# Mixture-of-experts block on one core: the down product of experts 0 to 6 computed transposed

## The chip, the core and the metric

One core of a Trainium2 chip runs the whole program. The metric is the device time of one execution in microseconds, as the device records it; the profile's span, from the first to the last instruction, is a little shorter. A core has TensorE (PE; its weight loads are shown as PEld), VectorE (DVE), ScalarE (ACT), GpSimd (POOL) and SyncE (SP, here only a DMA queue). Each engine works through its own instructions in order and waits on semaphores that others raise.

## The reference

2048 tokens (32 sequences of 64) of width 256 pass through a gated cross-attention and then through a top-1 mixture of 8 experts. Each expert has gate and up weights of 256x512 and down weights of 512x256. All is float32.

```python
def _L0_xattn_ref(hidden_states, memory_tokens, memory_mask):
    scores = jnp.einsum('bsd,bmd->bsm', hidden_states, memory_tokens) * scale
    scores = jnp.where(memory_mask[:, None, :], scores, neg_inf)
    attn = jax.nn.softmax(scores, axis=-1)
    readout = jnp.einsum('bsm,bmd->bsd', attn, memory_tokens)
    ...
def _L0_ffn_ref(hidden_states, router_w, gate_w, up_w, down_w):
    route = jax.nn.sigmoid(x @ router_w)
    max_ind = jnp.argmax(route, axis=1)
    max_prob = jnp.take_along_axis(route, max_ind[:, None], axis=1)
    for e in range(num_experts):
        mask = (max_ind == e)[:, None]
        h = jax.nn.silu(x @ gate_w[e]) * (x @ up_w[e])
        out = out + jnp.where(mask, h @ down_w[e], 0.0)
    out = out * max_prob
    ...
x = x + jnp.tanh(g_xattn[0]) * _L0_xattn_ref(_layernorm(x, axis=-1), ctx_2048, mask_BxS2_bk0)
x = x + jnp.tanh(g_ffn[0]) * _L0_ffn_ref(_layernorm(x, axis=-1), L0_ffn_router_w, L0_ffn_gate_w, L0_ffn_up_w, L0_ffn_down_w)
```

## The kernel before

The kernel has two phases. The first (to about 58 us) does the attention in pairs of 128-token tiles, the router, and a sort of the tokens by expert: each expert gets 288 slots (`CAP`), as three blocks of 128, 128 and 32 rows (`NB`, `ROWS`), and `slot_idx` says which token sits in which slot. The token rows with their normalisation factors go to a table in DRAM. This phase is not touched, but for one memset.

The second phase loops over the 8 experts. Products are made with nearly full float32 precision from three reduced-precision ones: every operand is split into a rounded part `_hi` and a remainder `_lo`, and hi*hi, lo*hi and hi*lo are accumulated. For an expert e:

- GpSimd gathers its 288 rows (`gather`, three indirect DMAs, one per block) into `xg`, which has 3 buffers, so `gather(e+3)` needs `output(e)` to be done. It scatters the results (`scatter(e)`, three indirect DMAs) behind `output(e)`, and the gathers of expert e+3 stand behind those scatters in its queue.
- ScalarE: `normalised(e, b)` makes `fx` of block b, `x_hi` rounds the transposed activations, `split_hi(e, m)` rounds the weights (m = 0 gate, 1 up, 2 down), `silu(n)` and `h_hi(n)` work on chunk n of the hidden activations. An expert has four chunks (`KI`) of 128 hidden units.
- VectorE: `split_lo(e, m)` makes the remainder of the weights, `x_lo` that of the activations, `product(n)` is silu(g) * u, `h_lo(n)` its remainder, `output(e)` multiplies the three blocks of the down product by the gate factor and adds the residual.
- TensorE: for each chunk c, `half` makes g(c), then u(c) (6 matmuls of 288 columns each, weights stationary); then `x_t(e+1)` transposes the next expert's activations into `pf_x` (6 transposes), and `down(e)` multiplies. In `down` the hidden activations `hT` are stationary (one load for each 128 slots) and 256 columns of down weights move: 4 chunks x 3 blocks x 3 = 36 matmuls. Its result in `pf_y` has slots on partitions, as `output` wants it.

There is no scheduler: each engine's order is the order of its code. `split_lo(e+1, 0)` and `split_hi(e+1, 0)` stand inside the last chunk of expert e; `x_lo(e+1)` and `split_lo(e+1, 1)`, `split_lo(e+1, 2)` close the expert. The weights have three buffers, so `split_hi(e, m)` waits for `down_done` of expert e-3.

Of the kernel before, what the change touches and what calls it, by code (L numbers as in the profile page):

```python
# [11 lines left out]
ACT = mybir.ActivationFunctionType  # L12
# [32 lines left out]
def gated_block(nc, x, ctx, ctx_t, mask, gates_in, router_w, gate_w, up_w, down_w, out):  # L45
# [34 lines left out]
    with ExitStack() as stack:  # L80
# [9 lines left out]
        def sems(*names):  # L90
# [19 lines left out]
        yo = sb("yo", [P, 2, NB, D])  # L110

# [121 lines left out]
            "hhi_ready", "hlo_ready", "down_done", "y_ready")  # L233
        (o_hot, o_slots, o_idx, o_expert, o_w, o_x, o_fx, o_fxT, o_xT, o_gu, o_silu, o_h, o_hT, o_hT_ready, o_down,
# [85 lines left out]
        def _(pool):  # L320
# [55 lines left out]
            pool.memset(hT_lo[:, :, CAP:WX].bitcast(F32), 0.0)  # L376
            pool.memset(row[:, :, ROWW - 1:ROWW], 0.0).then_inc(pads_ready, 1)
# [58 lines left out]
        def _(act):  # L436
# [109 lines left out]
            x_hi(0)  # L546
            for e in range(E):
                more = e + 1 < E
                for i in range(KI):
                    silu(KI * e + i)  # L550
                    if more and i < NB:
                        normalised(e + 1, i)
                    if more and i == NB:
                        split_hi(e + 1, 0)
                    h_hi(KI * e + i)
                if more:
                    x_hi(e + 1)
                    split_hi(e + 1, 1)
                    split_hi(e + 1, 2)
# [14 lines left out]
        def _(dve):  # L574
# [186 lines left out]
            def output(e):  # L761

                for b in range(NB):
                    if b != 1:
                        dve.wait_ge(down_done, 2 * e + (1, 2, 2)[b])
                    if b == 0:
                        wait(dve, stored[e % 2], 16 * NB * (e // 2))
                    n, r = ROWS[b], xg[:, e % 3, b, :]
                    dve.scalar_tensor_tensor(yo[0:n, e % 2, b, :], pf_y[0:n, b // 2, (b % 2) * D:(b % 2 + 1) * D],  # L769
                                             r[0:n, D + 2:D + 3], r[0:n, 0:D], ALU.mult, ALU.add).then_inc(y_ready, 1)  # L770
# [12 lines left out]
            for e in range(E):  # L783
                more = e + 1 < E
                if e > 0:
                    output(e - 1)
                for i in range(KI):
                    if more and i == KI - 1:
# [49 lines left out]
        def _(pe):  # L838
# [129 lines left out]

            def down(e):

                pe.wait_ge(wlo_ready, 3 * e + 3)
                wait(pe, y_ready, NB * e)
# [16 lines left out]
            for e in range(E):  # L989
                pe.wait_ge(xlo_ready, e + 1)  # L990
                for c in range(KI):
# [7 lines left out]
                    half(pf_u[n % 2], e, 1, c, u_done)  # L999
                if e + 1 < E:  # L1000
                    x_t(e + 1)
                down(e)
# [79 lines left out]
```

## Time and profile before

| what | value |
| --- | --- |
| time, median of 3 runs | 177.88 us (177.78 to 178.75) |
| the profiled execution: time | 179.5 us |
| its span | 177.8 us |
| matmul busy in the span | 142.5 us (80%) |
| weight loads busy | 129.9 us (73%) |
| VectorE busy | 116.3 us (65%) |
| ScalarE busy | 90.1 us (51%) |
| GpSimd busy | 69.1 us (39%) |

Matmuls overlap in the array, so a matmul's row lasts longer than the distance to the next one's start; the distance is what it costs. A row of a timeline gives start, length, line, operation, output <- inputs and shapes. "[0.51 <-ACT ...]" at its end is idle time of the engine before it and who ended it; without it the engine went on at once. Neighbours of one line are merged ("x3").

### The profile page before, as it was taken

What the parts mean: (1) busy time and instruction counts of PE and PEld (TensorE: products, weight loads), DVE (VectorE), ACT (ScalarE), POOL (GpSimd) and SP (SyncE); (2) the same over time, 40 slices, a digit from 0 to 9 for tenths busy, and PEclk for the clock granted to TensorE, in tenths of its full rate; (3) what the DMA queues carried; (4) which work ended last, traced back from release to release, by engine and by line L of the source; (5) the groups of instructions that cost most, each with busy time, mean ns of one, the idle gap of its engine ahead of it and who ended that gap; (6) DMA issues with size and microseconds to landing.
All of it is one profiled execution on the core that took longest, in us unless ns stands there. A gap on an engine that the chain in (4) does not pass through costs nothing.

```text
span 177.8 us, 2978 instructions
## 1 busy us (share of the span) xinstructions
PE 142.5 (80%) x988; PEld 129.9 (73%) x988; DVE 116.3 (65%) x318; ACT 90.1 (51%) x206; POOL 69.1 (39%) x96
## 2 busy tenths in 40 slices
PE   0799999994024902999999999999999999999700
PEld 0798998881012301999999999998999999989600
DVE  1654999879999901146858769668587686695300
ACT  2355677747050013366586567765865686645000
POOL 8881111122200677000175472681754726015050
PEclk9999999999655585589999999999999999999985
DMA  4982565599950493002455725835556311001020
GB/s 115 280 287 90 168 189 175 175 311 342 312 178 1 139 297 89 14 4 94 153 169 187 250 74 160 280 113 185 185 180 223 103 36 49 0 0 64 6 68 0
DMA packets 21877, 25.52 MB, mean 144 GB/s; under 512 B 2362, under 2 KB 16706, under 8 KB 21856
## 3 DMA queue, kind: packets, MB, share of 16 engines
q1 hardware_dynamic: 19360, 21.01, 36.6%
q0 software_dynamic: 2048, 4.23, 7.3%
q8 instruction: 10, 0.16, 0.4%
q14 instruction: 11, 0.09, 0.2%
q10 hardware_dynamic: 448, 0.02, 0.2%
HBM read 21.29 MB, written 4.49 MB: 145 GB/s over the span
## 4 chain that ended last, share of the span: by engine, by line
PE 73%; DVE 11%; DMA 6%; issue 3%; ACT 1%; POOL 1%; ACTq 1%; POOLq 0%; DVEq 0%
PE pf_y L982 6%; PE pf_y L980 6%; PE pf_y L981 6%; PE pf_g L964 6%; PE pf_u L964 6%; PE ps_s L869 6%; PE pf_g L965 5%; PE pf_g L966 5%; PE pf_u L965 5%; PE pf_u L966 5%; PE ps_w L854 4%; DMA xg<-rows_by_token,slot_idx 4%; PE ps_r L890 3%; PE pf_x L956 3%; PE ps_x L845 3%
## 5 line engine op out<-in xcount | busy, mean ns | idle before, releaser
L403 POOL DMA_INDIRECT out<-yo,slot_idx x24 | 23.3, 969 | 54.8 <-DVE yo L769 50.0
L393 POOL DMA_INDIRECT xg<-rows_by_token,slot_idx x24 | 27.9, 1162 | 17.4 <-issue 17.4
L739 DVE TENSOR_TENSOR w_lo<-w_raw,w_hi 128x1024 fp32r<-128x1024 f32 x24 | 28.6, 1223 | 6.8 <-ACT w_hi L512 6.8
L537 ACT ACTIVATE hT_hi<-h 128x288 fp32r<-128x288 f32 x32 | 14.2, 444 | 29.1 <-DVE h L753 27.9
L980 PE MATMUL pf_y<-w_hi,hT_hi 128*128 128x256 f32 x96 | 27.7, 289 | 0.0
L982 PE MATMUL pf_y<-w_hi,hT_lo 128*128 128x256 f32 x96 | 27.1, 282 | 0.0
L981 PE MATMUL pf_y<-w_lo,hT_hi 128*128 128x256 f32 x96 | 26.9, 281 | 0.0
L758 DVE TENSOR_TENSOR hT_lo<-h,hT_hi 128x288 fp32r<-128x288 f32 x32 | 14.7, 459 | 16.3 <-ACT hT_hi L537 16.3
L512 ACT ACTIVATE w_hi<-w_raw 128x1024 fp32r<-128x1024 f32 x24 | 24.3, 1048 | 0.0
L520 ACT ACTIVATE fx<-xg 128x256 f32<-128x256 f32 x24 | 14.1, 592 | 15.5 <-DMA xg<-rows_by_token,slot_idx 15.5
L964 PE MATMUL pf_g<-fxT_hi,w_hi 128*128 128x288 f32 x64 | 20.4, 319 | 1.5 <-DVE fxT_lo L745 1.5
L964 PE MATMUL pf_u<-fxT_hi,w_hi 128*128 128x288 f32 x64 | 20.1, 315 | 0.0
L966 PE MATMUL pf_g<-fxT_lo,w_hi 128*128 128x288 f32 x64 | 19.5, 305 | 0.0
L965 PE MATMUL pf_g<-fxT_hi,w_lo 128*128 128x288 f32 x64 | 19.5, 305 | 0.0
L966 PE MATMUL pf_u<-fxT_lo,w_hi 128*128 128x288 f32 x64 | 19.4, 303 | 0.0
L965 PE MATMUL pf_u<-fxT_hi,w_lo 128*128 128x288 f32 x64 | 19.4, 303 | 0.0
L981 PEld LDWEIGHTS pf_y<-w_lo,hT_hi 128*128 128x128 f32 x96 | 18.3, 190 | 0.0
L980 PEld LDWEIGHTS pf_y<-w_hi,hT_hi 128*128 128x128 f32 x96 | 18.0, 188 | 0.0
L982 PEld LDWEIGHTS pf_y<-w_hi,hT_lo 128*128 128x128 f32 x96 | 18.0, 187 | 0.0
L753 DVE TENSOR_TENSOR h<-sl,pf_u 128x288 f32<-128x288 f32 x32 | 14.2, 444 | 4.7 <-PE pf_u L966 4.7
L532 ACT ACTIVATE sl<-pf_g 128x288 f32<-128x288 f32 x32 | 12.8, 398 | 6.2 <-PE pf_g L966 6.2
L964 PEld LDWEIGHTS pf_g<-fxT_hi,w_hi 128*128 128x128 f32 x64 | 12.6, 197 | 3.5 <-DVE fxT_lo L745 1.9
(139 smaller groups left out, 291.8 us busy)
## 6 DMA issues: line engine op xcount, KB each, us to landing
w_raw<-in_gate_w SPq DMA_DIRECT2D x8, 512.0 KB, 3.3
w_raw<-in_up_w SPq DMA_DIRECT2D x8, 512.0 KB, 3.3
w_raw<-in_down_w SPq DMA_DIRECT2D x8, 512.0 KB, 5.3
row<-in_x SPq DMA_DIRECT2D x8, 256.0 KB, 3.7
ctxT<-in_ctx_t SPq DMA_DIRECT2D x16, 128.0 KB, 3.2
ctx_sb<-in_ctx SPq DMA_DIRECT2D x8, 256.0 KB, 3.6
rows_by_token<-row SPq DMA_DIRECT2D x1, 1560.0 KB, 6.4
rows_by_token<-row SPq DMA_DIRECT2D x1, 520.0 KB, 3.0
```

The source lines that it names most:

```text
L393: pool.indirect_dma_start(xg[0:n, e % 3, b, :], None, table, bass.IndirectOffsetOnAxis(ap=slot_idx[0:n, at:at + 1], axis=0), bounds_check= ...
L403: pool.indirect_dma_start(out_v, bass.IndirectOffsetOnAxis(ap=slot_idx[0:n, at:at + 1], axis=0), yo[0:n, e % 2, b, :], None, bounds_check= ...
L512: act.activation(w_hi[:, e % RING, m, :], w_raw[:, e % RAW, m, :], ACT.Copy).then_inc(whi_ready, 1)
L537: act.activation(hT_hi[:, n % KI, 0:CAP], h[:, n % 2, :], ACT.Copy).then_inc(hhi_ready, 1)
L739: dve.tensor_tensor(w_lo[:, s, m, :], w_raw[:, e % RAW, m, :], w_hi[:, s, m, :].bitcast(F32), ALU.subtract).then_inc(wlo_ready, 1)
L758: dve.tensor_tensor(hT_lo[:, n % KI, 0:CAP], h[:, n % 2, :], hT_hi[:, n % KI, 0:CAP].bitcast(F32), ALU.subtract).then_inc(hlo_ready, 1)
L964: pe.matmul(bank[:, 0:CAP], hi, fxT_hi[:, k, :], start=(k == 0), stop=False)
L965: pe.matmul(bank[:, 0:CAP], lo, fxT_hi[:, k, :], start=False, stop=False)
L966: i = pe.matmul(bank[:, 0:CAP], hi, fxT_lo[:, k, :], start=False, stop=(k == KD - 1))
L980: pe.matmul(y, hT_hi[:, k, t], hi, start=(k == 0 and b != 1), stop=False, skip_group_check=True)
L981: pe.matmul(y, hT_hi[:, k, t], lo, start=False, stop=False, skip_group_check=True)
L982: i = pe.matmul(y, hT_lo[:, k, t], hi, start=False, stop=(k == KI - 1), skip_group_check=True)
```

## The change

The down product of experts 0 to 6 is computed transposed. The down weights are stationary (128x128 blocks) and the 288 slots of `hT` move, so it takes 4 chunks x 2 halves of the width x 3 = 24 matmuls of 288 columns (`down_transposed`). The result has the width on partitions. ScalarE copies it from `pf_y` to `yT` (`evacuate_y`) ahead of the next expert's first silu; TensorE transposes it back into `pf_x` (`back`, 6 transposes) behind u(1) of the next expert; VectorE's `output` then reads `pf_x`, and stands behind `product(1)` and `h_lo(1)` of the next expert, where it stood ahead of `product(0)`. `x_t` now also waits until `output` has read `pf_x`. Expert 7 keeps the old product, with `output` at the end. The columns of `yT` beyond 288 are zeroed once by GpSimd.

```diff
--- before.py
+++ after.py
@@ -108,6 +108,7 @@
         hT_hi = sb("hT_hi", [P, KI, WX], F32R)
         hT_lo = sb("hT_lo", [P, KI, WX], F32R)
         yo = sb("yo", [P, 2, NB, D])
+        yT = sb("yT", [P, KD, WX])
 
         ow = w_raw[:, 0, :, :]
         ox = sb("ox", [P, COLS])
@@ -231,6 +232,7 @@
          hlo_ready, down_done, y_ready) = sems(
             "fx_ready", "fxT_done", "xhi_ready", "xlo_ready", "g_done", "u_done", "silu_done", "h_ready",
             "hhi_ready", "hlo_ready", "down_done", "y_ready")
+        yT_ready, back_done = sems("yT_ready", "back_done")
         (o_hot, o_slots, o_idx, o_expert, o_w, o_x, o_fx, o_fxT, o_xT, o_gu, o_silu, o_h, o_hT, o_hT_ready, o_down,
          o_y, o_out) = sems(
             "o_hot", "o_slots", "o_idx", "o_expert", "o_w", "o_x", "o_fx", "o_fxT", "o_xT", "o_gu", "o_silu", "o_h",
@@ -374,6 +376,7 @@
             rstd1(2)
             pool.memset(hT_hi[:, :, CAP:WX].bitcast(F32), 0.0)
             pool.memset(hT_lo[:, :, CAP:WX].bitcast(F32), 0.0)
+            pool.memset(yT[:, :, CAP:WX], 0.0)
             pool.memset(row[:, :, ROWW - 1:ROWW], 0.0).then_inc(pads_ready, 1)
             for k in range(3, PAIRS):
                 rstd1(k)
@@ -544,8 +547,16 @@
             for b in range(NB):
                 normalised(0, b)
             x_hi(0)
+            def evacuate_y(e):
+
+                act.wait_ge(down_done, 2 * e + 2)
+                wait(act, back_done, e)
+                act.activation(yT[:, :, 0:CAP], pf_y[:, :, 0:CAP], ACT.Copy).then_inc(yT_ready, 1)
+
             for e in range(E):
                 more = e + 1 < E
+                if e > 0:
+                    evacuate_y(e - 1)
                 for i in range(KI):
                     silu(KI * e + i)
                     if more and i < NB:
@@ -760,13 +771,16 @@
 
             def output(e):
 
+                y = pf_x if e + 1 < E else pf_y
+                if e + 1 < E:
+                    dve.wait_ge(back_done, e + 1)
                 for b in range(NB):
-                    if b != 1:
+                    if e + 1 == E and b != 1:
                         dve.wait_ge(down_done, 2 * e + (1, 2, 2)[b])
                     if b == 0:
                         wait(dve, stored[e % 2], 16 * NB * (e // 2))
                     n, r = ROWS[b], xg[:, e % 3, b, :]
-                    dve.scalar_tensor_tensor(yo[0:n, e % 2, b, :], pf_y[0:n, b // 2, (b % 2) * D:(b % 2 + 1) * D],
+                    dve.scalar_tensor_tensor(yo[0:n, e % 2, b, :], y[0:n, b // 2, (b % 2) * D:(b % 2 + 1) * D],
                                              r[0:n, D + 2:D + 3], r[0:n, 0:D], ALU.mult, ALU.add).then_inc(y_ready, 1)
 
             for m in range(3):
@@ -782,9 +796,9 @@
             x_lo(0)
             for e in range(E):
                 more = e + 1 < E
-                if e > 0:
-                    output(e - 1)
                 for i in range(KI):
+                    if e > 0 and i == 2:
+                        output(e - 1)
                     if more and i == KI - 1:
                         split_lo(e + 1, 0)
                     product(KI * e + i)
@@ -966,10 +980,34 @@
                     i = pe.matmul(bank[:, 0:CAP], hi, fxT_lo[:, k, :], start=False, stop=(k == KD - 1))
                 i.then_inc(ready, 1)
 
+            def down_transposed(e):
+
+                pe.wait_ge(wlo_ready, 3 * e + 3)
+                wait(pe, yT_ready, e)
+                for k in range(KI):
+                    pe.wait_ge(hlo_ready, KI * e + k + 1)
+                    for d in range(KD):
+                        at = slice(k * D + d * P, k * D + (d + 1) * P)
+                        hi, lo, y = w_hi[:, e % RING, 2, at], w_lo[:, e % RING, 2, at], pf_y[:, d, 0:CAP]
+                        pe.matmul(y, hi, hT_hi[:, k, 0:CAP], start=(k == 0), stop=False, skip_group_check=True)
+                        pe.matmul(y, lo, hT_hi[:, k, 0:CAP], start=False, stop=False, skip_group_check=True)
+                        i = pe.matmul(y, hi, hT_lo[:, k, 0:CAP], start=False, stop=(k == KI - 1), skip_group_check=True)
+                        if k == KI - 1:
+                            i.then_inc(down_done, 1)
+
+            def back(e):
+
+                pe.wait_ge(yT_ready, e + 1)
+                for b in range(NB):
+                    for d in range(KD):
+                        i = pe.transpose(pf_x[:, b // 2, (b % 2) * D + d * P:(b % 2) * D + (d + 1) * P],
+                                         yT[:, d, b * P:(b + 1) * P], ident[:, :])
+                i.then_inc(back_done, 1)
+
             def down(e):
 
                 pe.wait_ge(wlo_ready, 3 * e + 3)
-                wait(pe, y_ready, NB * e)
+                pe.wait_ge(yT_ready, e)
                 for k in range(KI):
                     pe.wait_ge(hlo_ready, KI * e + k + 1)
                     at = slice(k * D, (k + 1) * D)
@@ -997,9 +1035,14 @@
                     if c == 0:
                         pe.wait_ge(wlo_ready, 3 * e + 2)
                     half(pf_u[n % 2], e, 1, c, u_done)
+                    if e > 0 and c == 1:
+                        back(e - 1)
                 if e + 1 < E:
+                    wait(pe, y_ready, NB * e)
                     x_t(e + 1)
-                down(e)
+                    down_transposed(e)
+                else:
+                    down(e)
 
             def first():
                 pe.wait_ge(h_ready, KI * E)
```

What moves on each engine is shown for expert 1 and the end of expert 0. VectorE before, from `split_lo` of the next gate weights on: L739 is split_lo, L753 product, L758 h_lo, L745 x_lo, L769 output.

```order
L745 TENSOR_TENSOR fxT_lo<-pf_x,fxT_hi 128x576
L739 TENSOR_TENSOR w_lo<-w_raw,w_hi 128x1024 x2
L769 SCALAR_TENSOR_TENSOR yo<-pf_y,xg 128x256 x2
L769 SCALAR_TENSOR_TENSOR yo<-pf_y,xg 32x256
L753 TENSOR_TENSOR h<-sl,pf_u 128x288
L758 TENSOR_TENSOR hT_lo<-h,hT_hi 128x288
L753 TENSOR_TENSOR h<-sl,pf_u 128x288
L758 TENSOR_TENSOR hT_lo<-h,hT_hi 128x288
L753 TENSOR_TENSOR h<-sl,pf_u 128x288
L758 TENSOR_TENSOR hT_lo<-h,hT_hi 128x288
L739 TENSOR_TENSOR w_lo<-w_raw,w_hi 128x1024
L753 TENSOR_TENSOR h<-sl,pf_u 128x288
```

VectorE after, the same stretch (L750 split_lo, L764 product, L769 h_lo, L756 x_lo, L783 output):

```order
L756 TENSOR_TENSOR fxT_lo<-pf_x,fxT_hi 128x576
L750 TENSOR_TENSOR w_lo<-w_raw,w_hi 128x1024 x2
L764 TENSOR_TENSOR h<-sl,pf_u 128x288
L769 TENSOR_TENSOR hT_lo<-h,hT_hi 128x288
L764 TENSOR_TENSOR h<-sl,pf_u 128x288
L769 TENSOR_TENSOR hT_lo<-h,hT_hi 128x288
L783 SCALAR_TENSOR_TENSOR yo<-pf_x,xg 128x256 x2
L783 SCALAR_TENSOR_TENSOR yo<-pf_x,xg 32x256
L764 TENSOR_TENSOR h<-sl,pf_u 128x288
L769 TENSOR_TENSOR hT_lo<-h,hT_hi 128x288
L750 TENSOR_TENSOR w_lo<-w_raw,w_hi 128x1024
L764 TENSOR_TENSOR h<-sl,pf_u 128x288
```

The output rows have gone from ahead of the first product to behind the second h_lo, and read `pf_x`.

ScalarE before, at the border of the two experts (L537 h_hi, L526 x_hi, L512 split_hi, L532 silu, L520 normalised):

```order
L537 ACTIVATE hT_hi<-h 128x288
L526 ACTIVATE fxT_hi<-pf_x 128x576
L512 ACTIVATE w_hi<-w_raw 128x1024 x2
L532 ACTIVATE sl<-pf_g 128x288
L520 ACTIVATE fx<-xg 128x256
L537 ACTIVATE hT_hi<-h 128x288
```

ScalarE after (L540 h_hi, L529 x_hi, L515 split_hi, L554 the copy of the transposed result, L535 silu, L523 normalised):

```order
L540 ACTIVATE hT_hi<-h 128x288
L529 ACTIVATE fxT_hi<-pf_x 128x576
L515 ACTIVATE w_hi<-w_raw 128x1024 x2
L554 ACTIVATE yT<-pf_y 128x2x288
L535 ACTIVATE sl<-pf_g 128x288
L523 ACTIVATE fx<-xg 128x256
L540 ACTIVATE hT_hi<-h 128x288
```

One copy of 2x288 columns now stands between split_hi and the first silu.

TensorE before, the end of u(1) and the start of g(2) of expert 1 (L964 to L966 are the three products of a half):

```order
L964 MATMUL pf_u<-fxT_hi,w_hi 128x288
L965 MATMUL pf_u<-fxT_hi,w_lo 128x288
L966 MATMUL pf_u<-fxT_lo,w_hi 128x288
L964 MATMUL pf_g<-fxT_hi,w_hi 128x288
L965 MATMUL pf_g<-fxT_hi,w_lo 128x288
L966 MATMUL pf_g<-fxT_lo,w_hi 128x288
```

TensorE after (L978 to L980 a half, L1003 the transposes back):

```order
L978 MATMUL pf_u<-fxT_hi,w_hi 128x288
L979 MATMUL pf_u<-fxT_hi,w_lo 128x288
L980 MATMUL pf_u<-fxT_lo,w_hi 128x288
L1003 MATMUL pf_x<-ident,yT 128x128 x6
L978 MATMUL pf_g<-fxT_hi,w_hi 128x288
L979 MATMUL pf_g<-fxT_hi,w_lo 128x288
L980 MATMUL pf_g<-fxT_lo,w_hi 128x288
```

Six transposes now stand between u(1) and g(2).

## Rows read from the trace of the kernel before

**Rows 1.** The page, its first line.
```profile
span 177.8 us, 2978 instructions
```

**Rows 2.** Stretch: length, busy (count) of PE, PEld, DVE, ACT, POOL; clock, DMA.
```profile
108.00:120.00 12.00, 12.00 (x93) 11.55 (x92) 8.89 (x16) 8.04 (x16) 6.61 (x7) 1.00 0.56 181
```

**Rows 3.** Timeline of VectorE: start, length, line, operation, idle before it.
```profile
77.11 0.46 DVE L753 TENSOR_TENSOR h<-sl,pf_u 128x288 f32<-128x288 f32 x1 [1.15 <-PE pf_u L966]
...
84.49 2.36 DVE L739 TENSOR_TENSOR w_lo<-w_raw,w_hi 128x1024 fp32r<-128x1024 f32 x2 [0.19 <-ACT w_hi L512]
...
108.28 2.36 DVE L739 TENSOR_TENSOR w_lo<-w_raw,w_hi 128x1024 fp32r<-128x1024 f32 x2 [0.19 <-ACT w_hi L512]
110.56 1.25 DVE L769 SCALAR_TENSOR_TENSOR yo<-pf_y,xg 128x256 f32<-128x256 f32 x3
111.74 0.43 DVE L753 TENSOR_TENSOR h<-sl,pf_u 128x288 f32<-128x288 f32 x1
...
113.06 0.45 DVE L753 TENSOR_TENSOR h<-sl,pf_u 128x288 f32<-128x288 f32 x1
...
114.39 0.45 DVE L753 TENSOR_TENSOR h<-sl,pf_u 128x288 f32<-128x288 f32 x1
...
116.59 1.23 DVE L739 TENSOR_TENSOR w_lo<-w_raw,w_hi 128x1024 fp32r<-128x1024 f32 x1 [0.79 <-ACT w_hi L512]
...
120.18 2.36 DVE L739 TENSOR_TENSOR w_lo<-w_raw,w_hi 128x1024 fp32r<-128x1024 f32 x2 [0.19 <-ACT w_hi L512]
```

**Rows 4.** Timeline of ScalarE, same columns, same expert.
```profile
106.67 0.64 ACT L526 ACTIVATE fxT_hi<-pf_x 128x576 fp32r<-128x576 f32 x1
...
109.61 0.41 ACT L532 ACTIVATE sl<-pf_g 128x288 f32<-128x288 f32 x1 [0.41 <-PE pf_g L966]
...
112.85 0.59 ACT L520 ACTIVATE fx<-xg 128x256 f32<-128x256 f32 x1
113.54 0.45 ACT L537 ACTIVATE hT_hi<-h 128x288 fp32r<-128x288 f32 x1
```

**Rows 5.** Waits by pair, 76 to 178 us: total, times, longest.
```profile
DVE h L753 <- PE pf_u L966: 1.3, 2, 1.1
```

**Rows 6.** Timeline of TensorE, same columns (76.70 and 163.15 are experts 0 and 7).
```profile
76.70 0.30 PE L966 MATMUL pf_u<-fxT_lo,w_hi 128*128 128x288 f32 x1
...
103.64 0.82 PE L956 MATMUL pf_x<-ident,fx 128*128 128x128 f32 x6
104.21 0.37 PE L980 MATMUL pf_y<-w_hi,hT_hi 128*128 128x256 f32 x1
104.42 0.28 PE L981 MATMUL pf_y<-w_lo,hT_hi 128*128 128x256 f32 x1
...
108.61 0.30 PE L964 MATMUL pf_g<-fxT_hi,w_hi 128*128 128x288 f32 x1
...
109.56 0.40 PE L964 MATMUL pf_u<-fxT_hi,w_hi 128*128 128x288 f32 x1
...
110.33 0.29 PE L966 MATMUL pf_u<-fxT_lo,w_hi 128*128 128x288 f32 x1
...
111.94 0.30 PE L966 MATMUL pf_u<-fxT_lo,w_hi 128*128 128x288 f32 x1
112.23 0.40 PE L964 MATMUL pf_g<-fxT_hi,w_hi 128*128 128x288 f32 x1
...
163.15 0.28 PE L980 MATMUL pf_y<-w_hi,hT_hi 128*128 128x256 f32 x1
```

**Rows 7.** Timeline of GpSimd, first phase.
```profile
14.60 0.69 POOL L351 TENSOR_TENSOR rs<-ve,minus_half 128x2 f32<-128x2 f32 x1 [1.90 <-DVE ve L589]
```

**Rows 8.** Line 393, the gathers, 100 to 150 us: issue to landing.
```profile
DMA to landing us min/median/max: 2.2/2.9/4.5
```

**Rows 9.** Timeline of GpSimd, first two gathers of one expert.
```profile
115.71 1.07 POOL L393 DMA_INDIRECT xg<-rows_by_token,slot_idx  x1 [0.30 <-issue]
117.08 1.64 POOL L393 DMA_INDIRECT xg<-rows_by_token,slot_idx  x1 [0.31 <-issue]
```

## The prediction

> **What bounds the kernel now.** I looked first at the end of the run. The span is 177.8 us [rows 1]; the part that the change touches is the loop over the experts, in which one expert looks like the next. The busy table of a 12 us stretch of it [rows 2] shows TensorE busy all 12.00 us, VectorE 8.89 and ScalarE 8.04, with a granted clock of 1.00, which is the 2.4 GHz level. The chain that ended last runs through TensorE's matmuls there as well. Read alone, these two views say that TensorE is the bound and that fewer matmul columns must pay. The timelines say something else, so they come next.
>
> On VectorE [rows 3] an expert is a fixed sequence. I call X the start of its second weight subtraction (split_lo of the up weights), and take the expert with X = 108.28. split_lo for up and down runs from X, then the three output operations at X+2.28, product(0) at X+3.46, product(1) at X+4.78, product(2) at X+6.11, and the next X at 120.18. From product(0) to the next X VectorE waits only for ScalarE: product, rounding on ScalarE (0.48 us later [rows 4]), h_lo, next product. One such turn takes 1.33 us (113.06 to 114.39). The output is glued to the split_lo before it and product(0) to the output. So X to X is a closed ring of VectorE and ScalarE work of 11.90 us; the whole wait of VectorE for a u matmul is 1.3 us in 2 cases in 102 us [rows 5]. From the first X, 84.49, to 120.18 there are three turns, 35.69/3 = 11.90.
>
> TensorE [rows 6] is nearly as long but waits in that ring: u(0) could have followed g(0) at 108.61 + 6 x 0.134 = 109.41 and starts at 109.56, when split_lo(up) is done; g(2) could start at 112.07 and starts at 112.23, after product(0). Each wait costs another 0.10 in the first matmul behind it (109.56 to 110.33 is 0.77 for five steps of 0.134). Its own work is 11.90 - 0.31 - 0.20 = 11.39 us per expert.
>
> **Down product.** Before, 36 matmuls take 104.21 to 108.61, 4.40 us: 0.09 extra in the first (0.21 to the next) and 0.12 each. After, 24 matmuls of 288 columns; the gate and up matmuls have this shape and follow each other in 0.134 us (110.33 to 111.94 is 12 steps). 0.09 + 24 x 0.134 = 3.31 us, so TensorE saves 1.09 us in each of experts 0 to 6. None of it is on the ring, since the loop's VectorE never waits for the end of the down product once output has moved. The saving isn't even taken up by TensorE: its down matmuls for k=3 need h_lo(3). In before they would be reached 0.09 + 27 x 0.12 = 3.3 us into the product; after, 0.09 + 18 x 0.134 = 2.5 us in. They will wait there, and u(0) of the next expert waits again for split_lo(up).
>
> **Evacuation of yT.** ScalarE copies 2x288 columns out of PSUM; the nearest row is x_hi, same bank layout and size, 0.64 us [rows 4]. It comes after split_hi(up, down), which ends at 109.20 = X+0.92 (silu(0) starts at 109.61 behind 0.41 of idle time), and before silu(0). It ends near X+1.5, and normalised(0) starts at about X+1.7. product(0) can't start before u(0) is done at X+2.44 (below). Price 0; without that cover it would be 0.64 on the ring.
>
> **Transposes back.** Six transposes behind u(1); the six of x_t take 0.57 us (103.64 to 104.21) and make the next matmul 0.09 longer: 0.66 us of TensorE per expert. They delay g(2), but they end (last one 0.82 after the first starts) at X+3.79+0.82 = X+4.6, and output isn't reached until X+5.4. Their direct price on the ring is 0. Lower bound 0; upper bound 0.66 if output waited for them.
>
> **Output moved behind product(1).** This is the term that decides. The ring loses 1.18 us at its head (110.56 to 111.74) and gains 1.18 us between product(1) and product(2). It would be even if product(0) and product(1) both came 1.18 earlier. They can't, for TensorE holds them:
> - u(0) starts at X+1.28 as now; its last matmul starts at X+2.05 (110.33) and lasts 0.29. To VectorE it takes 0.10 (in expert 0 the u matmul of 76.70 ends at 77.00 and its product starts at 77.11): product(0) is at X+2.44, 1.02 earlier than now.
> - g(1) and u(1) follow without a gap. The last matmul of u(1) starts at X+3.66 (111.94), ends at 3.96, and product(1) is at X+4.06, only 0.72 earlier than now.
> - h_lo(1) and the turn of 1.33 bring output to X+5.39, product(2) to X+5.39+1.18 = X+6.57, against X+6.11: 0.46 later.
> - From product(2) to the next X nothing is changed: 120.18 - 114.39 = 5.79. So X to X becomes 12.36 us, against 11.90.
>
> TensorE's u(2) ends at X+6.2 and g(3) at X+7.0, ahead of product(2) and of silu(3) (which follows h_hi(2)), so they don't add. The freed wait at g(2) doesn't help the ring.
>
> **Start and end.** Expert 0 has no output in its loop in either kernel, so X of expert 1 stays. Six intervals of +0.46 make +2.8 us. In the last expert nothing follows on the ring and TensorE alone counts: its X is now 84.49 + 6 x 11.90 = 155.89, and down(7) starts at 163.15, X+7.26. After: 111.94 + 0.134 = X+3.79 for the transposes, 0.66 with the first matmul's extra, then 24 steps of 0.134: X+7.67, so +0.4. h_lo(3) is done by X+9.4, before k=3. The tail is the same (output, three scatters).
>
> Sum: 2.8 + 0.4 = +3.2 us. The extra memset on GpSimd stands ahead of a 1.90 us wait of that engine for VectorE [rows 7], which hides it: 0. The profiled execution took 179.5 us for its 177.8 us span, so it would take 182.7; it lies 1.6 above the median of the three runs, 177.88, and 177.88 + 3.2 gives **181.0 us**. The latency from u(1) to product(1) is the open size: ScalarE's silu(0) starts 0.04 behind the modelled end of g(0) (108.61 + 5 x 0.134 + 0.29 = 109.57), which would take 6 x 0.06 = 0.4 off. Rounding of the six steps and a little of rival C on top, this case alone spans 180.3 to 181.8.
>
> **Rival A, TensorE is the bound (8 in 100).** By the busy table TensorE does 11.39 - 1.09 + 0.66 = 10.96 us per expert, 0.94 less than now. If the ring gave way, the time would fall by 1.1 in expert 0, 6 x 0.94 in 1 to 6, and rise 0.15 in the last: -6.6, about 171.3 us. For it speaks the 12.00 of 12.00; against it that TensorE waits twice per expert already with more work than it will have. It decides only if product(2) comes before X+5.6. The Trainium skill (Perfetto Trace Analysis, "Identifying the Most-Contended Engine") says to judge TensorE by its weight loads' busy time and to work on the most occupied engine. The row has weight loads busy for 11.55 of 12.00 us, the highest after the matmuls [rows 2], so that rule points to this rival and its 171.3 us; the ring's rows point away from it.
>
> **Rival B, no change that can be measured (8 in 100).** If product(1) came at X+3.6, as it would with the ring alone (2.28 + 1.33), output would sit 1.18 earlier at the head and 1.18 later in the middle, X to X would stay at 11.90, and only the last expert's 0.4 be left: 178.2 us. It needs u(1) ready 0.5 us before the timeline has it, or that VectorE's turn behind product(1) is shorter than 1.33. Against it: u(1)'s position hangs on u(0), which waits for split_lo(up). Within 0.5% is about what a measurement of this kernel can tell from no change.
>
> **Rival C, the gathers come late (18 in 100).** Output moves from X+2.28 to X+5.39, and the scatters and then the gathers wait for it on GpSimd's queue. The first gather of an expert starts 5.15 us after output (110.56 to 115.71): at X+10.54 after. Landing takes 2.2 to 4.5 us [rows 8], so X+12.7 to X+15.0, that is -0.3 to 2.7 us behind the next X, where normalised(0) is due at 1.7 and hurts product(1) only beyond about 2.7. The second gather starts 1.37 later, X+11.91, lands by X+16.4, 4.05 behind the next X at worst; normalised(1), 0.59 long, must start by about 3.95 to leave h_hi(1) at product(1)+0.48 = 4.54. So the cover is nearly nil. What fills it up: the second gather is issued in 1.64 us where the first takes 1.07 [rows 9]; it lies over a split_lo (116.59 to 117.82). After the change the third scatter (X+9.3) meets the split_lo of the next gate weights. If that adds 0.6 us, the second gather lands at 4.65 and every expert whose gather is issued inside the loop, five of them, loses up to 0.6: +3.0, about 182.5 at half of it and 184.0 at the most. The Trainium skill (SBUF — State Buffer, "Who interferes with whom") says that a VectorE instruction with two SBUF inputs locks out a GpSimd instruction that reads SBUF. The trace agrees as far as the 1.64 beside 1.07 goes.
>
> **Numbers.** Likeliest case 66 in 100 at 181.0; C 18; A 8; B 8. Faster 0.08, same 0.08, slower 0.84. The range leaves A and B out with half of C: 179.4 to 183.0.
>
> **What would show it.** In the new profile: X to X near 12.36 instead of 11.90; product(1) following u(1), output 1.33 behind it, product(2) directly behind output; TensorE idle before the down matmuls of k=3 (about 0.6 us) and before u(0) (about 0.6); the down matmuls 0.134 apart; ScalarE's copy of yT near 0.64 and hidden; no wait of g(2). Wrong it would be if X to X came out under 11.8 (then the ring wasn't one), if output waited for the transposes, or if normalised waited for a gather.

## The result, and the profile after

The changed kernel takes 187.57 us (median of 6 runs, 186.35 to 189.53), the kernel before 177.89 us (6 runs). The ratio is 1.053, with a 95% interval of 1.048 to 1.059: slower by 9.7 us, where 3.2 was forecast and 183.0 was the upper end of the range. The sign was right and the size wrong by a factor of three. In this document medians in us are over all executions, while ratios and their intervals leave out slow ones (over 1.5% above the fastest of the same kernel); the profile of "changed, early, product(3) first" in the table below is of such an execution.

The first page of the changed kernel, span and busy times:

```profile
span 185.5 us, 2908 instructions
...
PE 137.9 (74%) x946; PEld 123.9 (67%) x946; DVE 116.9 (63%) x318; ACT 93.8 (51%) x213; POOL 74.3 (40%) x97
```

TensorE is busy for less time (137.9 us, before 142.5) in a longer span, so it isn't what got slower. The table of stretches shows it, in two stretches of the changed kernel; columns as in [rows 2]:

```profile
96.00:108.00 12.00, 8.92 (x68) 8.45 (x66) 6.01 (x14) 5.38 (x13) 4.76 (x5) 1.00 0.41 127
144.00:156.00 12.00, 9.08 (x67) 8.59 (x67) 8.63 (x15) 8.05 (x15) 7.46 (x6) 1.00 0.14 44
```

TensorE, 12.00 of 12.00 before, is busy 8.92 and 9.08 of 12.00 us here. Its clock stays at 1.00, the 2.4 GHz level, in spite of those idle times.

The ring, from one start of split_lo(up) to the next (X to X, as in the prediction), tells where the time went. Each X is a row of VectorE's timeline; before, it was 11.90 every time. Here, on VectorE (L750 split_lo, L764 product, L769 h_lo, L783 output; start, length, line, operation, idle time before it):

```profile
93.73 2.36 DVE L750 TENSOR_TENSOR w_lo<-w_raw,w_hi 128x1024 fp32r<-128x1024 f32 x2 [0.19 <-ACT w_hi L515]
96.17 0.46 DVE L764 TENSOR_TENSOR h<-sl,pf_u 128x288 f32<-128x288 f32 x1
...
97.77 0.45 DVE L764 TENSOR_TENSOR h<-sl,pf_u 128x288 f32<-128x288 f32 x1 [0.18 <-PE pf_u L980]
101.55 0.46 DVE L769 TENSOR_TENSOR hT_lo<-h,hT_hi 128x288 fp32r<-128x288 f32 x1 [3.33 <-ACT hT_hi L540]
101.93 1.25 DVE L783 SCALAR_TENSOR_TENSOR yo<-pf_x,xg 128x256 f32<-128x256 f32 x3
103.11 0.43 DVE L764 TENSOR_TENSOR h<-sl,pf_u 128x288 f32<-128x288 f32 x1
...
108.88 2.36 DVE L750 TENSOR_TENSOR w_lo<-w_raw,w_hi 128x1024 fp32r<-128x1024 f32 x2 [0.19 <-ACT w_hi L515]
```

X to X is 108.88 - 93.73 = 15.15 us. product(0) at X+2.44 and product(1) at X+4.04 stand where the prediction has them (2.44, 4.06); output follows h_lo(1) after 0.38 and product(2) follows output after 1.18, as forecast. But between product(1) and h_lo(1) VectorE waits 3.33 us for ScalarE's h_hi. On ScalarE in the same ring (L554 the copy of yT, L523 normalised, L540 h_hi):

```profile
94.54 0.64 ACT L554 ACTIVATE yT<-pf_y 128x576 f32<-128x576 f32 x1
...
95.49 0.60 ACT L523 ACTIVATE fx<-xg 128x256 f32<-128x256 f32 x1
...
100.58 0.60 ACT L523 ACTIVATE fx<-xg 128x256 f32<-128x256 f32 x1 [3.19 <-DMA xg<-rows_by_token,slot_idx]
101.09 0.43 ACT L540 ACTIVATE hT_hi<-h 128x288 fp32r<-128x288 f32 x1
```

The copy of yT is 0.64 us and hidden. h_hi(1) is late since normalised(1) stands ahead of it in ScalarE's queue and waits 3.19 us for the second gather. On GpSimd (L406 scatter, L396 gather) and on SyncE's queue (L277 weight loads):

```profile
90.75 1.39 POOL L406 DMA_INDIRECT out<-yo,slot_idx  x1 [0.30 <-issue]
92.45 1.18 POOL L396 DMA_INDIRECT xg<-rows_by_token,slot_idx  x1 [0.31 <-issue]
93.94 1.91 POOL L396 DMA_INDIRECT xg<-rows_by_token,slot_idx  x1 [0.31 <-issue]
...
109.10 1.90 POOL L396 DMA_INDIRECT xg<-rows_by_token,slot_idx  x1 [0.31 <-issue]
```

```profile
91.39 0.37 SPq L277 DMA_DIRECT2D w_raw<-in_gate_w  x1
94.98 0.37 SPq L277 DMA_DIRECT2D w_raw<-in_up_w  x1
96.11 0.37 SPq L277 DMA_DIRECT2D w_raw<-in_down_w  x1
```

The second gather is issued at 93.94, takes 1.91 us to issue (1.64 in [rows 9]), and its rows are there at 100.56, 6.6 us later. Meanwhile the loads of up and down weights have been issued at 94.98 and 96.11. The whole loop of this delay: output at 101.93, the next second gather at 109.10 (7.17 us later; 6.52 was forecast), its landing, normalised(1), output again 1.35 later. This loop closes on itself, so a ring takes 12.34 us or 7.17 + landing + 1.35, whichever is longer: the second gathers that rings 2 to 6 wait for land in 6.6, 5.3, 5.0, 6.1 and 3.7 us, which gives 15.1, 13.8, 13.5, 14.6 and, below 12.34, 12.2. For the gathers of 92 to 140 us:

```profile
DMA to landing us min/median/max: 3.0/4.8/6.6
```

against 2.2/2.9/4.5 in [rows 8]. The totals of the waits in the second phase:

```profile
ACT fx L523 <- DMA xg<-rows_by_token,slot_idx: 10.6, 9, 3.2
PE pf_y L992 <- DVE hT_lo L769: 6.9, 7, 1.4
```

The kernel before has no wait of the first kind in its expert loop.

X to X in the six rings, all from rows of VectorE's timeline of one profiled execution each, and the ratio to the kernel before with its interval:

| kernel | ring 1 | 2 | 3 | 4 | 5 | 6 | sum | ratio |
| --- | --- | --- | --- | --- | --- | --- | --- | --- |
| before | 11.90 | 11.89 | 11.90 | 11.90 | 11.90 | 11.90 | 71.4 | 1 |
| changed kernel | 12.34 | 15.15 | 13.81 | 13.51 | 14.62 | 12.35 | 81.8 | 1.053 (1.048 to 1.059) |
| output moved alone | 12.33 | 14.17 | 13.87 | 13.06 | 13.81 | 13.07 | 80.3 | 1.047 (1.040 to 1.054) |
| changed, gathers early | 12.33 | 12.31 | 12.31 | 12.33 | 12.33 | 12.31 | 73.9 | 1.023 (1.015 to 1.031) |
| changed, first try at the loads | 12.32 | 15.39 | 13.46 | 13.30 | 14.25 | 12.32 | 81.0 | 1.068 (1.063 to 1.073) |
| changed, back behind u(0) | 12.10 | 12.10 | 12.10 | 12.10 | 12.11 | 12.10 | 72.6 | 1.013 (1.007 to 1.020) |
| changed, up and down loads later | 12.33 | 13.07 | 12.34 | 12.34 | 13.03 | 12.35 | 75.5 | 1.028 (1.019 to 1.036) |
| before, product(3) first | 11.37 | 11.38 | 11.37 | 11.37 | 11.38 | 11.37 | 68.2 | 0.985 (0.976 to 0.994) |
| changed, early, product(3) first | 11.12 | 10.91 | 10.91 | 10.89 | 10.89 | 10.91 | 65.6 | 0.962 (0.953 to 0.972) |
| the same, back behind u(0) | 10.86 | 10.87 | 10.86 | 10.87 | 10.86 | 10.87 | 65.2 | 0.955 (0.947 to 0.964) |
| before, early, product(3) first | 11.25 | 11.24 | 11.26 | 11.24 | 11.25 | 11.25 | 67.5 | 0.974 (0.962 to 0.986) |
| as the fastest, gathers not early | 10.92 | 13.72 | 10.67 | 11.68 | 10.68 | 10.95 | 68.6 | 0.983 (0.974 to 0.992) |

Rings 1 and 6 of the changed kernel wait for no late gather: 12.34 and 12.35, forecast 12.36. Rings 2 to 5 have 7.7 us on top. From X of expert 7 to the end of the span it is 185.5 - 163.17 = 22.3 us, before 21.9: the forecast 0.4. So from the first X on, the changed profile is longer by 10.4 + 0.4 = 10.8 us. The span is only 7.7 longer, because the first X comes 3.1 us earlier (81.39 against 84.49). That part of the program is nearly the same in all these kernels, and it wanders between profiled executions (81.39 to 84.49 in the kernels that leave the order on VectorE in expert 0 as it was). So the rings carry the argument, and the ratios of whole executions less. The medians, over several runs, differ by 9.7.

### The profile page after: what moved, and what is told of

The parts are those of the page before. It is cut to its first block, busy times and chain, and to the rows that moved or that the text cites. A ratio compares the mean times of both kernels' runs of the same rounds, so it can differ in the third digit from the quotient of the medians.

```text
span 185.5 us, 2908 instructions
## 1 busy us (share of the span) xinstructions
PE 137.9 (74%) x946; PEld 123.9 (67%) x946; DVE 116.9 (63%) x318; ACT 93.8 (51%) x213; POOL 74.3 (40%) x97
## 4 chain that ended last, share of the span: by engine, by line
PE 28%; DMA 19%; DVE 18%; issue 13%; POOL 8%; ACT 7%; SPq 2%; POOLq 1%; DVEq 0%; ACTq 0%
DMA xg<-rows_by_token,slot_idx 16%; POOL out L406 5%; PE ps_s L883 4%; DVE yo L783 4%; ACT w_hi L515 3%; PE ps_r L904 3%; POOL xg L396 3%; DMA row<-in_x 3%; PE ps_w L868 3%; PE pf_u L978 2%; DVE w_lo L750 2%; PE pf_g L978 2%; PE pf_u L980 2%; PE pf_u L979 2%; DVE a_val L680 2%
## 5 line engine op out<-in xcount | busy, mean ns | idle before, releaser
L406 POOL DMA_INDIRECT out<-yo,slot_idx x24 | 26.3, 1094 | 59.7 <-DVE yo L783 54.8
L396 POOL DMA_INDIRECT xg<-rows_by_token,slot_idx x24 | 29.9, 1246 | 17.4 <-issue 17.4
L750 DVE TENSOR_TENSOR w_lo<-w_raw,w_hi 128x1024 fp32r<-128x1024 f32 x24 | 28.6, 1222 | 6.8 <-ACT w_hi L515 6.8
L769 DVE TENSOR_TENSOR hT_lo<-h,hT_hi 128x288 fp32r<-128x288 f32 x32 | 14.7, 458 | 24.1 <-ACT hT_hi L540 24.1
L540 ACT ACTIVATE hT_hi<-h 128x288 fp32r<-128x288 f32 x32 | 14.1, 442 | 26.4 <-DVE h L764 26.4
L523 ACT ACTIVATE fx<-xg 128x256 f32<-128x256 f32 x24 | 14.3, 598 | 25.6 <-DMA xg<-rows_by_token,slot_idx 25.5
L515 ACT ACTIVATE w_hi<-w_raw 128x1024 fp32r<-128x1024 f32 x24 | 24.3, 1048 | 0.0
L992 PE MATMUL pf_y<-hT_hi,w_hi 128*128 128x288 f32 x56 | 17.9, 320 | 6.9 <-DVE hT_lo L769 6.9
L978 PE MATMUL pf_u<-fxT_hi,w_hi 128*128 128x288 f32 x64 | 20.1, 314 | 2.5 <-DVE w_lo L750 2.5
L978 PE MATMUL pf_g<-fxT_hi,w_hi 128*128 128x288 f32 x64 | 20.6, 321 | 1.5 <-DVE fxT_lo L756 1.5
L980 PE MATMUL pf_g<-fxT_lo,w_hi 128*128 128x288 f32 x64 | 19.5, 305 | 0.0
L980 PE MATMUL pf_u<-fxT_lo,w_hi 128*128 128x288 f32 x64 | 19.3, 301 | 0.0
L764 DVE TENSOR_TENSOR h<-sl,pf_u 128x288 f32<-128x288 f32 x32 | 14.3, 448 | 6.3 <-PE pf_u L980 5.7
L994 PE MATMUL pf_y<-hT_lo,w_hi 128*128 128x288 f32 x56 | 16.6, 296 | 0.0
L993 PE MATMUL pf_y<-hT_hi,w_lo 128*128 128x288 f32 x56 | 16.5, 295 | 0.0
L992 PEld LDWEIGHTS pf_y<-hT_hi,w_hi 128*128 128x128 f32 x56 | 10.5, 188 | 8.5 <-DVE hT_lo L769 8.5
L978 PEld LDWEIGHTS pf_u<-fxT_hi,w_hi 128*128 128x128 f32 x64 | 12.5, 195 | 4.1 <-DVE w_lo L750 4.1
L535 ACT ACTIVATE sl<-pf_g 128x288 f32<-128x288 f32 x32 | 12.8, 399 | 4.5 <-PE pf_g L980 4.5
L970 PE MATMUL pf_x<-ident,fx 128*128 128x128 f32 x48 | 7.6, 293 | 8.6 <-ACT fx L523 5.4
L978 PEld LDWEIGHTS pf_g<-fxT_hi,w_hi 128*128 128x128 f32 x64 | 12.6, 197 | 2.0 <-DVE fxT_lo L756 1.9
```

Of the source, the lines that this page charges most:

```text
L396: pool.indirect_dma_start(xg[0:n, e % 3, b, :], None, table, bass.IndirectOffsetOnAxis(ap=slot_idx[0:n, at:at + 1], axis=0), bounds_check= ...
L406: pool.indirect_dma_start(out_v, bass.IndirectOffsetOnAxis(ap=slot_idx[0:n, at:at + 1], axis=0), yo[0:n, e % 2, b, :], None, bounds_check= ...
L515: act.activation(w_hi[:, e % RING, m, :], w_raw[:, e % RAW, m, :], ACT.Copy).then_inc(whi_ready, 1)
L523: i = act.activation(fx[:, b, :], r[:, 0:D], ACT.Identity, bias=r[:, D + 1:D + 2], scale=r[:, D:D + 1])
L750: dve.tensor_tensor(w_lo[:, s, m, :], w_raw[:, e % RAW, m, :], w_hi[:, s, m, :].bitcast(F32), ALU.subtract).then_inc(wlo_ready, 1)
L769: dve.tensor_tensor(hT_lo[:, n % KI, 0:CAP], h[:, n % 2, :], hT_hi[:, n % KI, 0:CAP].bitcast(F32), ALU.subtract).then_inc(hlo_ready, 1)
```

## The experiments

My theory M: the moved output costs 2.6 us on the ring of VectorE and ScalarE, and the rest comes through the gathers, which wait for output. Rival T: the transposed product itself, with its copy and its transposes, is what costs.

**Output moved alone.** In the kernel before, nothing but this:

```diff
-                if e > 0:
-                    output(e - 1)
                 for i in range(KI):
+                    if e > 0 and i == 2:
+                        output(e - 1)
```

> The kernel before with one thing changed: output(e-1) stands behind product(1) and h_lo(1), as in the changed kernel, and reads pf_y of the old down product. No transposed product, no copy on ScalarE, no transposes back. Theory M (the moved output is what costs, through the gathers that wait for it): X to X is 12.3 to 12.4 us in the rings in which no gather is late (before: 11.90) and 13.5 to 15 in the four rings that wait for the second gather, which lands 5.0 to 6.6 us after its issue; about 186.5 us, within 2 of the changed kernel's 187.6. Rival T (the transposed product, the copy and the transposes back cost the time): 178 to 180 us, X to X at most 12.3, no waits for gathers.

185.73 us, ratio 1.047 (1.040 to 1.054), beside 1.053 (1.048 to 1.059) of the whole change. Ring 1, which waits for no late gather, takes 12.33; the five others take 13.06 to 14.17, where four late rings of 13.5 to 15 were expected. Ring 6 is late too (13.07): its second gather lands in 4.5 us although no weights are being loaded, and 7.17 + 4.5 + 1.35 is 13.0. Normalised waits for gathers:

```profile
ACT fx L520 <- DMA xg<-rows_by_token,slot_idx: 12.2, 13, 1.9
```

Nearly all of the loss is there without any transposed product. Rival T falls.

**Gathers early.** The changed kernel with four buffers of gathered rows:

```diff
-        xg = sb("xg", [P, 3, NB, COLS])
+        xg = sb("xg", [P, 4, NB, COLS])
...
-                if e >= 3:
-                    pool.wait_ge(y_ready, NB * (e - 2))
+                if e >= 4:
+                    pool.wait_ge(y_ready, NB * (e - 3))
...
-                scatter(e)
                 if e + 3 < E:
                     gather(e + 3)
+                scatter(e)
```

> The changed kernel with four buffers for the gathered rows, and gather(e+3) issued ahead of scatter(e), so that no gather waits for the output that was moved. Theory M: no wait of normalised for a gather, X to X 12.36 in all six rings as the ring of VectorE and ScalarE without gathers gives, about 181.0 us. Rival T: stays above 185. A third reading (GpSimd's longer issues are the cause, not the order) would leave part of the waits and 182 to 185.

181.57 us, ratio 1.023 (1.015 to 1.031). Three of the seven X:

```profile
95.80 2.36 DVE L750 TENSOR_TENSOR w_lo<-w_raw,w_hi 128x1024 fp32r<-128x1024 f32 x2 [0.19 <-ACT w_hi L515]
...
108.11 2.36 DVE L750 TENSOR_TENSOR w_lo<-w_raw,w_hi 128x1024 fp32r<-128x1024 f32 x2 [0.19 <-ACT w_hi L515]
...
120.42 2.36 DVE L750 TENSOR_TENSOR w_lo<-w_raw,w_hi 128x1024 fp32r<-128x1024 f32 x2 [0.19 <-ACT w_hi L515]
```

12.31 to 12.33 in all six rings, and no wait for a gather. The increase of 2.3% of 177.9 is 4.1 us (2.7 to 5.5) where the ring's sum gave 3.2. What the prediction calls its likeliest case is this kernel, not the changed one.

**Loads of weights behind the gather, first try.** One line in SyncE's queue:

```diff
                     wait(sp, wlo_ready, 3 * (e - RAW) + m + 1)
+                    if e >= RAW + 2 and m == 1:
+                        sp.wait_ge(gathered[(e - 2) % 3][1], 16 * ((e - 2) // 3 + 1))
```

> The changed kernel, where the loads of the up and down weights (three experts ahead) are issued only once the second gather in flight has landed. The order of the gathers and of output is as in the changed kernel. Theory M with shared DMA engines as the reason of the late landing: the second gather lands about 3.7 us after its issue, as it does in the ring of the changed kernel without weight loads, instead of 5.0 to 6.6; X to X falls to 12.4 to 12.8 in the four slow rings, 181 to 183 us. Rival (VectorE's split_lo slows GpSimd's descriptors, the loads don't matter): landing stays at 5.0 or more, 186 to 188 us.

189.17 us, ratio 1.068 (1.063 to 1.073). This says nothing against the loads as the cause: they were issued when they were before, since I had taken the raw weights to have three buffers. They have two, so the line named a gather that had landed long ago. So it is the changed kernel once more, with a ring of 15.39 in place of 15.15, and yet it is 1.4% slower, more than the two intervals leave. In the two profiled executions the rings are not longer (81.0 against 81.8 us); the first X comes later (84.14 against 81.39), and the added line acts only behind it. Why that part is longer stays open.

**The same with the right gather** (`(e - 1)` in place of `(e - 2)`).

> The changed kernel, where the load of the up weights (and the down load queued behind it) is issued only once the second gather then in flight has landed. In the run before, the condition named the gather of one expert earlier and was already met, so nothing moved. With two buffers for the raw weights the load issued at X+1.2 is that of two experts ahead, and the gather in flight that of one expert less. Theory M with shared DMA engines: the second gather lands 3.5 to 4.2 us after its issue instead of 5.0 to 6.6, X to X 12.4 to 12.9 in the four slow rings, 181.5 to 183.5 us. Rival: VectorE's split_lo delays GpSimd, the loads don't matter: landing 5.0 or more, 186 us or more.

182.03 us, ratio 1.028 (1.019 to 1.036). The loads of up and down weights now stand behind the landing of the second gather. GpSimd's row of that gather in the third ring, SyncE's rows of the loads (gate, up, down), the gathers' landing between 92 and 140 us, and ScalarE's waits for them:

```profile
107.67 1.90 POOL L398 DMA_INDIRECT xg<-rows_by_token,slot_idx  x1 [0.31 <-issue]
```

```profile
105.11 0.37 SPq L279 DMA_DIRECT2D w_raw<-in_gate_w  x1
111.40 0.37 SPq L279 DMA_DIRECT2D w_raw<-in_up_w  x1
111.81 0.47 SPq L279 DMA_DIRECT2D w_raw<-in_down_w  x1
```

```profile
DMA to landing us min/median/max: 1.9/3.1/4.5
...
ACT fx L525 <- DMA xg<-rows_by_token,slot_idx: 3.1, 6, 1.1
```

The gather is still issued in 1.90 us, at the same place over split_lo, but it lands in 3.6 to 4.5 us instead of 5.0 to 6.6. The rings are 12.34 twice and 13.03 to 13.07 twice, and the four slow rings have 1.4 us left of 7.7. Both the landings and the two longer rings came out a little above what was expected (3.5 to 4.2 us, 12.4 to 12.9 us). So most of the delay comes from the weight loads issued behind the gather; the slower issue and a landing of 4.5 us give the two rings of 13.0. The Trainium skill (Trainium Kernel Development and Optimization, "Key Constraints") says that DMAs issued from SyncE's, ScalarE's and GpSimd's queues all run on the same 16 DMA engines and interleave. The trace agrees: the same gather lands 1.4 to 2.1 us sooner (5.0 and 6.6 against 3.6 and 4.5) when the other queue's loads are held back.

**Transposes back behind u(0), output behind product(0).** In the changed kernel:

```diff
-                    if e > 0 and i == 2:
+                    if e > 0 and i == 1:
                         output(e - 1)
...
-                    if e > 0 and c == 1:
+                    if e > 0 and c == 0:
                         back(e - 1)
```

> The changed kernel with the transposes back behind u(0) instead of u(1), and output behind product(0) and h_lo(0) instead of product(1) and h_lo(1). Everything that hangs on output comes 1.6 us earlier in the ring. Theory M: X to X without gathers 12.1 us; the second gather is late by 0 to 0.6 us in place of 1.2 to 2.8; 179.5 to 182 us. If the price were that of the transposed product itself (rival T), it would stay within 1 us of the changed kernel, 187.6.

179.17 us, ratio 1.013 (1.007 to 1.020). 12.10 in all six rings, as forecast; the second gather, expected to be late by 0 to 0.6 us, isn't late at all, and normalised waits for no gather. Output comes 1.6 us earlier, and product(1), before which normalised(1) must be done, 0.9 later (X+4.95). The second and the third gather beside X = 94.29:

```profile
93.18 1.02 POOL L396 DMA_INDIRECT xg<-rows_by_token,slot_idx  x1 [0.31 <-issue]
94.51 1.81 POOL L396 DMA_INDIRECT xg<-rows_by_token,slot_idx  x1 [0.30 <-issue]
```

The second gather is issued ahead of the next split_lo(up) and the loads, takes 1.02 us to issue and lands in 2.9; the third, of 32 rows, is now the one beside the loads and lands in 5.8, in time for normalised(2). So two things changed together, more lead and a faster landing of the second gather, and this run doesn't tell them apart. The place of output and of the transposes takes the ratio from 1.053 to 1.013.

**Product(3) ahead of split_lo, in the kernel before.** Since VectorE and ScalarE form the ring, shorten the ring:

```diff
+                    product(KI * e + i)
                     if more and i == KI - 1:
                         split_lo(e + 1, 0)
-                    product(KI * e + i)
```

> The kernel before with one change of order on VectorE: product(3) stands ahead of split_lo of the next gate weights, not behind it. If VectorE and ScalarE are the ring that sets 11.90 us, as I hold, it shortens by about 1.2 us, TensorE's own 11.39 us per expert becomes the bound, and X to X is 11.4 to 11.55: 174.5 to 175.5 us, a ratio near 0.985. If TensorE had been the bound of the kernel before, nothing would change: 177 to 178.

174.70 us, ratio 0.985 (0.976 to 0.994), X to X 11.37. That is TensorE's own 11.39 us of the prediction. In the stretch of 96 to 108 us, columns as in [rows 2]:

```profile
96.00:108.00 12.00, 12.00 (x97) 12.00 (x96) 9.59 (x17) 7.85 (x15) 6.10 (x6) 1.00 0.59 179
```

Weight loads are busy 12.00 of 12.00 (11.55 in [rows 2]) and matmuls 12.00. Now TensorE binds.

**The transposed product on top of that.** The changed kernel with gathers early and product(3) ahead of split_lo (the two diffs above).

> The changed kernel with the gathers early (four buffers) and product(3) ahead of split_lo. The ring without gathers was 12.32; less 1.28 it is 11.0 to 11.1, and TensorE's own work 10.96 us. Now the saving of the transposed product should show: X to X 11.0 to 11.2, 172 to 173.5 us, a ratio of 0.97 to 0.98 to the kernel before. If the transposed product brings nothing even where TensorE is the bound, it stays at the 11.4 to 11.55 of the order change alone.

170.87 us, ratio 0.962 (0.953 to 0.972), X to X 10.89 to 10.91 from ring 2 on, a little under the 11.0 to 11.2 expected; TensorE's work was put at 10.96.

**And with the transposes behind u(0).**

> As the kernel of this call with early gathers and product(3) ahead of split_lo, and the transposes back behind u(0), output behind product(0). Its ring would be 12.10 less 1.28 = 10.8, so TensorE's 10.96 us binds: X to X 10.95 to 11.1, 171.5 to 173 us. If it is no faster than the kernel with the transposes behind u(1), TensorE binds in both.

169.75 us, ratio 0.955 (0.947 to 0.964), X to X 10.87. It beats the kernel before by 4.5% and the changed one by 9.3% (0.955/1.053), more than was expected (171.5 to 173 us). The stretch of 96 to 108 us of this kernel:

```profile
96.00:108.00 12.00, 12.00 (x95) 12.00 (x94) 9.43 (x17) 9.62 (x20) 8.21 (x8) 1.00 0.56 185
```

TensorE is busy throughout, here as in the kernel with the transposes behind u(1), so it holds both. The two intervals overlap, and at most 0.04 us per ring is all that the traces show between them.

**All of it but the transposed product.** The kernel before with early gathers and product(3) first.

> The kernel before with product(3) ahead of split_lo and with the early gathers (four buffers), so all of the fastest kernel but the transposed product and what belongs to it. If TensorE is the bound after the order change, the early gathers bring nothing here: X to X 11.38 as with the order change alone, a ratio of 0.983 to 0.987. Then the difference to the kernels with the transposed product (10.91 and 10.87 us) is the transposed product's own worth. Rival: the gathers were part of the gain, and this kernel gets under 11.2 too.

173.91 us, ratio 0.974 (0.962 to 0.986), X to X 11.25. I had expected 11.38. TensorE waits neither here nor in the kernel with three buffers: the matmuls only follow each other a little closer (between 96 and 142 us 0.132 us in place of 0.134 in g and u, 0.120 in place of 0.122 in the down product). That makes up the 0.12 us per ring; whether the early gathers cause it stays open. By the traces the transposed product is worth 11.25 - 10.87 = 0.38 us per ring; the two intervals of the ratios (0.962 to 0.986, 0.947 to 0.964) just touch. TensorE's sum gives 1.09 - 0.66 = 0.43.

**The fastest kernel without the early gathers.**

> The fastest kernel without the early gathers: three buffers, the gathers behind the scatters and so behind output; transposes back behind u(0), product(3) ahead of split_lo. Without gathers its ring is 10.87. The second gather is issued about 7 us behind output (X+3.8) and lands 4 to 6.6 us later, X+14.8 to X+17.4, which is 3.9 to 6.5 us behind the next X, where it is due at about 4.9: X to X 10.9 to 12.5, a ratio of 0.965 to 1.0, with waits of normalised for gathers of 1 to 8 us in total. If it equals the kernel with early gathers (ratio 0.955), the gathers don't matter once output stands behind product(0).

174.66 us, ratio 0.983 (0.974 to 0.992). Rings from 10.67 to 13.72 (12.5 was the most expected), and normalised waits again:

```profile
ACT fx L523 <- DMA xg<-rows_by_token,slot_idx: 5.3, 5, 3.5
```

With a shorter ring the lead isn't enough, and the early gathers make the difference to 0.955.

## Why the prediction was wrong

**What bounds the kernel**: right. The ring of VectorE and ScalarE sets 11.90 us. When it is shortened, X to X falls to 11.37 (TensorE's own work was put at 11.39) with TensorE busy throughout, and with the early gathers to 11.25. The rule of the most occupied engine would have given 171.3 us. The Trainium skill (Perfetto Trace Analysis, "Identifying the Most-Contended Engine") points to TensorE by its weight loads; here it held only once the ring was out of the way, and the trace of the kernel before spoke against it.

**Down product, copy, transposes**: right in place and size. The down matmuls of the changed kernel on TensorE (L992 to L994), the transposes back (L1003):

```profile
85.18 0.82 PE L1003 MATMUL pf_x<-ident,yT 128*128 128x128 f32 x6
...
89.62 0.38 PE L992 MATMUL pf_y<-hT_hi,w_hi 128*128 128x288 f32 x1
...
91.97 0.30 PE L994 MATMUL pf_y<-hT_lo,w_hi 128*128 128x288 f32 x1
92.75 0.40 PE L992 MATMUL pf_y<-hT_hi,w_hi 128*128 128x288 f32 x1 [0.48 <-DVE hT_lo L769]
```

18 matmuls from 89.62 to 91.97 + 0.13, then TensorE waits for h_lo(3) until 92.75: 0.65 us (0.6 forecast). The six transposes are 0.82 from first start to last end.

**Output moved**: right on the ring. 12.34, 12.35 and, with the gathers out of the way, 12.31 to 12.33, where 12.36 was forecast. **The last expert**: right too, down(7) starts at 170.80, X+7.63 (7.67 forecast).

**Rival C, the gathers**: here it failed. I named the mechanism and the second gather as the place, and found "the cover is nearly nil", but gave it 18 in 100 and at most +3.0 us on top. It took 7.7 us. The term that was wrong is "Landing takes 2.2 to 4.5 us": these were landings of gathers that meet, at most, one load of gate weights. With output 3.1 us later, the second gather meets the up and down loads, issued 1.0 and 2.2 us behind it, and lands in 5.0 to 6.6 us. I had moved the gather in time but kept the price that it had in its old place. The second part, GpSimd's longer issues, was named (0.6 us) and measured as 7.17 - 6.52 = 0.65. The bound of five experts was four here: the last gathers go out when no weights are left to load, the second lands in 3.7, and ring 6 is 12.35 (with output moved alone it landed in 4.5, and all five rings were late).

The old landing was misread too. The 4.5 us that the prediction takes as the worst is the top of a range over three gathers of an expert; the second alone, the one that matters, landed in 4.4, 4.2, 4.2, 4.5 and 3.5 us in the kernel before. The one issued at 117.08 [rows 9]:

```profile
DMA to landing us min/median/max: 4.2/4.2/4.2
```

With the longer issue, for which the 1.64 of [rows 9] already spoke, landings of 4.2 to 4.5 us give 7.17 + 4.2 + 1.35 = 12.7 to 7.17 + 4.5 + 1.35 = 13.0 per ring, above 12.36; two rings of the kernel with later loads show 13.03 and 13.07. So 18 in 100 was too low even at the old landing, and the size missed with the new one. A slip beside it, with no effect on the sum: X+12.7 is 0.4 behind the next X, where the prediction has -0.3.

On the rule on the shared port (the Trainium skill, SBUF — State Buffer, "Who interferes with whom"): the issue of a 128-row gather over split_lo takes 1.90 us, that of the 32-row scatter over the split_lo before it 1.39, where about 1.0 and 0.9 are seen away from it. With the transposes behind u(0) it is the second gather that takes 1.02, and the third, now over split_lo, 1.81: the long issue goes with split_lo and not with one of the gathers. That fits a lock between VectorE's two-input subtraction and GpSimd. No run here separates the port from other reasons.

## What to carry to other kernels

When an edit delays an instruction that another queue waits for, follow that queue to its last DMA and list what else is in flight at the new time: a landing time holds only for the neighbours with which it was measured, and only for that very transfer, not as a range over several. A ring of two engines can set the pace under a third that looks fully busy; measure it as the distance between two equal instructions, and shorten it before saving work on the third. The transposed product was worth 0.4 us per expert only after that.

## What the runs showed of the hardware that I had not expected

A gather of 128 rows (some 130 KB) that was issued just ahead of two 512 KB weight loads from another queue landed in 5.0 to 6.6 us in the changed kernel (4.5 to 5.6 with output moved alone), against 3.6 to 4.5 with these loads held back and 3.6 to 4.5 with none left to load (3.7 in the changed kernel, 4.5 with output moved alone). So a transfer that was issued first is delayed by those issued behind it; what sets 3.6 or 4.5 without them stays open. TensorE's granted clock stayed at 1.00 in stretches in which it was busy only 8.92 of 12.00 us.
